# A two-layer graph attention kernel: graph 0's x and every x1 transposed centred only, head vectors spread as two-row pairs, new orders

**Profiler page.** The page is one execution under the profiler, slowest core; times in us unless marked ns, Lnnn a source line. Parts: engine busy times, 40 slices in busy tenths (PEclk is TensorE's granted clock), DMA queues, the critical chain, the costliest instruction groups (busy, mean ns, idle before and its releaser), DMA issues.

```text
span 140.0 us, 3015 instructions; the slowest of 8 cores (137.8 to 140.0 us)
## 1 busy us (share of the span) xinstructions
PE 133.0 (95%) x914; PEld 122.6 (88%) x914; DVE 117.4 (84%) x432; ACT 108.6 (78%) x296; POOL 28.4 (20%) x39
## 2 busy tenths in 40 slices
PE   7699899999999999999999999999999999999682
PEld 6178889989999999998999989999989989978481
DVE  0698399999999989899999599797989759998862
ACT  4044399999999999998989899968944387994760
POOL 2345604030197100002000000005033101135000
PEclk9999999999999999999999999999999999999998
DMA  4999876100000000000000000000000000000114
GB/s 113 208 300 311 201 93 81 51 2 0 2 0 5 0 0 0 5 0 2 5 2 0 0 0 5 0 0 0 0 5 0 2 2 0 5 0 0 75 75 150
DMA packets 5062, 5.95 MB, mean 43 GB/s; under 512 B 948, under 2 KB 3380, under 8 KB 5048
## 3 DMA queue, kind: packets, MB, share of 16 engines
q1 hardware_dynamic: 5040, 5.77, 17.1%
q10 hardware_dynamic: 8, 0.01, 0.0%
HBM read 4.73 MB, written 1.05 MB: 41 GB/s over the span
## 4 chain that ended last, share of the span: by engine, by line
PE 87%; DVE 5%; DMA 3%; issue 2%; ACT 1%; POOL 0%; POOLq 0%; DVEq 0%; ACTq 0%
PE ps L1466 41%; PE ps L1510 7%; PE ps L1580 7%; PE ps L1635 5%; PE ps L1538 5%; PE ps L1550 5%; PE ps L1656 4%; PE ps L1491 4%; DMA x_in<-in_x 3%; PE ps L1569 2%; PE ps L1679 2%; PE ps L1531 1%; PE ps L1650 1%; PE ps L1668 1%; DVE stats_x L1238 1%
## 5 line engine op out<-in xcount | busy, mean ns | idle before, releaser
L1466 PE MATMUL ps<-Wo_lo,cat_hi 128*128 128x258 f32 x64 | 18.5, 290 | 0.0
L1466 PE MATMUL ps<-Wo_hi,cat_hi 128*128 128x258 f32 x64 | 18.1, 283 | 0.0
L1466 PE MATMUL ps<-Wo_hi,cat_lo 128*128 128x258 f32 x64 | 18.1, 282 | 0.0
L968 ACT ACTIVATE work<-work,row_min_h 128x256 f32<-128x256 f32 x32 | 16.4, 538 | 0.4 <-DVE row_min_h L1262 0.4
L1002 ACT ACTIVATE work<-ps 128x512 f32<-128x512 f32 (+1 forms) x21 | 12.2, 581 | 4.2 <-PE ps L1538 3.0
L1303 DVE SCALAR_TENSOR_TENSOR work<-work,ps 128x512 f32<-128x512 f32 (+1 forms) x21 | 13.6, 653 | 0.9 <-ACT work L1008 0.8
L1466 PE MATMUL ps<-probsT_lo,val_hi 128*128 128x256 f32 x48 | 14.3, 298 | 0.0
L1262 DVE CUSTOM_DVE_ANT_0 work<-work,mask_first 128x256 f32<-128x256 f32 x36 | 13.6, 418 | 0.3 <-ACT work L961 0.3
L961 ACT ACTIVATE work<-ps,fcol_heads 128x256 f32<-128x256 f32 x32 | 13.4, 495 | 0.5 <-PE ps L1491 0.5
L1466 PE MATMUL ps<-probsT_hi,val_lo 128*128 128x256 f32 x48 | 13.4, 279 | 0.0
L1466 PE MATMUL ps<-probsT_hi,val_hi 128*128 128x256 f32 x48 | 13.4, 279 | 0.0
(11 more groups left out here) (152 smaller groups left out, 398.5 us busy)
## 6 DMA issues: line engine op xcount, KB each, us to landing
x_in<-in_x SPq DMA_DIRECT2D x4, 256.0 KB, 6.8
work<-in_L_gnn_W_heads SPq DMA_DIRECT2D x4, 256.0 KB, 5.4
work<-in_L_gnn_W_out SPq DMA_DIRECT2D x3, 256.0 KB, 7.5
out<-x_in SPq DMA_DIRECT2D x3, 256.0 KB, 2.0
adj_sb<-in_adj SPq DMA_DIRECT2D x1, 256.0 KB, 7.3
y_centred<-in_L_gnn_W_out SPq DMA_DIRECT2D x1, 256.0 KB, 9.3
late<-in_L_gnn_a_out SPq DMA_DIRECT2D x1, 256.0 KB, 9.4
Wu<-in_L_gnn_w SPq DMA_DIRECT2D x1, 256.0 KB, 8.1
```

Source lines behind the costliest of these rows:

```text
L968: nc.scalar.activation(probs_of(n, g)[:, m, :], probs_of(n, g)[:, m, :], ACT.Exp, scale=-1.0, bias=row_min[n][:, g, m:m + 1], accum_out=ro ...
L1466: ins = nc.tensor.matmul(out_ap, l, r, start=first and i == 0, stop=final and i == 2)
```

**Old kernel.**

- time, median of 3 runs: 141.52 us (140.79 to 141.75)
- span of the profiled execution, slowest core: 140.0 us
- spans of the 8 cores: 137.8 to 140.0 us
- PE busy: 133.0 us (95%)
- DVE busy: 117.4 us (84%)
- ACT busy: 108.6 us (78%)
- POOL busy: 28.4 us (20%)
- chain that ended last: PE 87%, DVE 5%, DMA 3%, issue 2%, ACT 1%

**Computes.**

```python
h = relu(layernorm(x))                        # per node, over 256 features
# four heads: Wh = h @ W[h];  f1 = Wh @ a[h, :256];  f2 = Wh @ a[h, 256:]
# e = leaky(f1[:, None] + f2[None, :]), masked by adj; head = elu(softmax(e) @ Wh)
# a fifth attention over the four heads' result with W_out, a_out, then elu
y = relu(out @ w1 + b1) @ w2 + b2 + out
x = x + layernorm(y) * gamma + beta           # called x1 below
h = relu(layernorm(x))
# last attention with W (256 x 128) and a, slope 0.2; result and h @ W side by side
x = x + concat([attention, h @ W], -1)
```

**Change tried.**

1. `a_heads` is written to row 0 and row 1 of each quarter of a cleared `a_rows` (two loads, each behind a memset). ScalarE rounds the block to fp32r (`high_a`), VectorE makes `a - high` of every row 0 and leaves row 1 of the pair at `a` (`split_a`, one scalar_tensor_tensor with a factor of -1 or 0 per row), and `spread_a` multiplies a pair of rows with ones in fp32r instead of one row in fp32.
2. Graph 0's x is centred only (`centre_x`), transposed and multiplied; `rstd` is applied where the products are copied out (`whole_keep`, `fcol_keep`).
3. Every x1 is centred only (`centre_x1`), and `rstd` is applied in `last_keep`.
4. `keep_clock` has four places with 7, 3, 1 and 5 products. The first three stand ahead of everything on TensorE in the order 1, 7, 3, and the group of 3 waits for x of graph 0. The group of 5 is now the last of TensorE's instructions.
5. The orders of all engines, the banks and the places of the transposed probabilities are new tables.

```diff
-IDLE_PRODUCTS = (5, 1, 5)
+IDLE_PRODUCTS = (7, 3, 1, 5)
 TENSOR = {
-    "keep_clock 0": (0,),
-    "spread_a 2": (1,),
-    "spread_a 1": (2,),
-    "spread_a 0": (3,),
-    "spread_a 3": (4,),
-    "turn_x m1": (5, None, None, None),
-    "keep_clock 1": (6,),
-    "whole 0 1": (7,),
-    "turn_x m0": (8, None, None, None),
-    "whole 1 1": (9,),
-    "whole 0 0": (10,),
-    "fcol": (11, None, None, None),
+    "keep_clock 2": (0,),
+    "keep_clock 0": (1,),
+    "keep_clock 1": (2,),
+    "turn_x m0": (3, None, None, None),
+    "spread_a 2": (4,),
+    "spread_a 0": (5,),
+    "spread_a 3": (6,),
+    "spread_a 1": (7,),
+    "turn_x m1": (8, None, None, None),
+    "whole 0 0": (9,),
+    "whole 0 1": (10,),
+    "whole 1 1": (11,),
+    "fcol": (12, None, None, None),
...
-    "keep_clock 2": (136,),
...
+    "keep_clock 3": (142,),
...
             load(x_in[0][:], graph_rows(x, 0), x_loaded[0])
+            sp.wait_ge(rows_cleared, 1)
+            load(a_rows[1:P:P // H, :], a_heads, loaded_a)
...
             def whole_keep(i, m):
 
+                act.wait_ge(*ln_rstd.half("rsqrt x", 0, m))
                 act.wait_ge(*whole_made.whole(f"whole {i} {m}", 0))
-                hi_copy(val_whole[:, m, 2 * i * D:2 * (i + 1) * D], bank(f"whole {i} {m}", 0), whole_kept)
+                nc.scalar.activation(val_whole[:, m, 2 * i * D:2 * (i + 1) * D], bank(f"whole {i} {m}", 0), ACT.Identity,
+                                     scale=rstd["x"][:, 0, m:m + 1]).then_inc(whole_kept.on["act"], 1)
...
+                act.wait_ge(*ln_rstd.half("rsqrt x1", g, m))
                 act.wait_ge(*last_made.whole(f"last_values {m}", g))
-                hi_copy(last_vals[g % 2][:, m, :], bank(f"last_values {m}", g)[:, 0:LW], last_kept)
-
+                nc.scalar.activation(last_vals[g % 2][:, m, :], bank(f"last_values {m}", g)[:, 0:LW], ACT.Identity,
+                                     scale=rstd["x1"][:, g, m:m + 1]).then_inc(last_kept.on["act"], 1)
+
+            def high_a():
+
+                act.wait_ge(loaded_a, 32)
+                hi_copy(a_part[:], a_rows[:], a_high)
+
+            act.wait_ge(rows_cleared, 1)
             load(a_rows[0:P:P // H, :], a_heads, loaded_a)
...
+            def split_a():
+
+                dve.wait_ge(*a_high.whole("high_a", 0))
+                nc.vector.scalar_tensor_tensor(out=a_split[:], in0=a_part[:].bitcast(F32), scalar=less_high[:, 0:1], in1=a_rows[:],
+                                               op0=ALU.mult, op1=ALU.add).then_inc(a_divided.on["dve"], 1)
+
...
+            def centre_x(g, m):
+
+                dve.wait_ge(*ln_chain.whole(ln_name("aggregate", "x", m), g))
+                dve.nop(nofuse=True)
+                nc.vector.tensor_scalar(xn[g % 2][:, m, :], x_in[g][:, m, :], moments["x"][:, g, m, 0:1], None,
+                                        ALU.subtract).then_inc(xn_done.on["dve"], 1)
...
-            def norm_x1(g, m=None):
+            def centre_x1(g, m=None):
 
                 if g >= 2:
                     for reached in h1T_turned.all("turn_x1", g - 2):
                         dve.wait_ge(*reached)
-                normalise(g, "x1", m, x1[g], x1n[g % 2], x1n_done)
+                dve.wait_ge(*ln_chain.whole(ln_name("aggregate", "x1", m), g))
+                dve.nop(nofuse=True)
+                for at in halves_of(m):
+                    nc.vector.tensor_scalar(x1n[g % 2][:, at, :], x1[g][:, at, :], moments["x1"][:, g, at, 0:1], None,
+                                            ALU.subtract).then_inc(x1n_done.on["dve"], 1)
...
             def keep_clock(i):
 
                 freed(pe, f"keep_clock {i}", 0)
+                if i == 1:
+                    pe.wait_ge(x_loaded[0], 16)
...
-                quarter = slice(P // H * h, P // H * h + 1)
+                pair = slice(P // H * h, P // H * h + 2)
                 freed(pe, f"spread_a {h}", 0)
-                pe.wait_ge(loaded_a, 16)
-                nc.tensor.matmul(bank(f"spread_a {h}", 0), ones[quarter, :], a_rows[quarter, :], start=True, stop=True
+                pe.wait_ge(*a_divided.whole("split_a", 0))
+                nc.tensor.matmul(bank(f"spread_a {h}", 0), ones[pair, :].bitcast(F32R), a_split[pair, :], start=True, stop=True
                                  ).then_inc(a_spread.on["pe"], 1)
```

More of the change, by code:

```diff
@@ new lines @@
+    "row h0": (17, 35, 49, 70),
+    "whole 1 0": (18,),
+    "values 2": (None, 19, 38, 65),
+    "values 0": (None, 20, 51, 59),
+    "values 5": (None, 21, 42, 63),
+    "values 3": (None, 22, 44, 64),
+    "values 1": (None, 23, 39, 69),
+    "turn h2": (24, 55, 73, 85),
+    "values 4": (None, 25, 37, 60),
+    "turn h1": (26, 40, 61, 93),
+    "attend h2": (28, 62, 79, 95),
+    "turn h3": (29, 43, 75, 91),
+    "attend h1": (32, 45, 67, 96),
+    "attend h3": (34, 46, 82, 99),
+    "turn h0": (36, 50, 66, 83),
@@ new lines @@
+    "attend h0": (41, 56, 74, 86),
+    "merge 1": (48, 78, 88, 102),
+    "merge 0": (52, 77, 89, 103),
+    "row merge": (58, 87, 92, 105),
+    "turn merge": (68, 90, 98, None),
+    "attend merge": (72, 94, 101, None),
+    "ffn_up": (81, 97, 104, None),
+    "ffn_down": (84, 100, 107, None),
+    "turn_x1": (106, 108, 122, None),
+    "turn merge m0": (None, None, None, 109),
+    "last_values 1": (110, 117, 126, 133),
+    "last_values 0": (111, 116, 125, 134),
+    "turn merge m1": (None, None, None, 112),
@@ new lines @@
+    "attend merge m0": (None, None, None, 113),
+    "row last": (114, 119, 129, 136),
+    "attend merge m1": (None, None, None, 115),
+    "ffn_up m0": (None, None, None, 118),
+    "ffn_up m1": (None, None, None, 120),
+    "ffn_down m0": (None, None, None, 121),
+    "ffn_down m1": (None, None, None, 123),
+    "turn last": (124, 128, 135, None),
+    "attend last": (127, 132, 137, None),
+    "turn_x1 m0": (None, None, None, 130),
+    "turn_x1 m1": (None, None, None, 131),
+    "turn last m0": (None, None, None, 138),
@@ L95 @@
+    "turn last m1": (None, None, None, 139),
+    "attend last m0": (None, None, None, 140),
+    "attend last m1": (None, None, None, 141),
+    "keep_clock 3": (142,),
 }
 SCALAR = {
[L97 to L100, removed]
+    "high_a": (0,),
+    "whole_x m0": (1, None, None, None),
+    "whole_x m1": (2, None, None, None),
+    "w_hi 0 1": (3,),
     "w_hi 1 1": (4,),
-    "w_hi 1 0": (5,),
-    "whole_keep 0 1": (6,),
@@ L156 @@
[L156 to L167, removed]
+    "x_hi": (None, 9, 30, 66),
@@ new lines @@
+    "scores h2": (10, 42, 67, 95),
+    "scores h1": (11, 31, 53, 89),
+    "exps h2": (12, 58, 74, 98),
+    "whole_keep 1 0": (13,),
+    "scores h0": (14, 39, 61, 87),
+    "scores h3": (15, 32, 71, 107),
+    "value_hi 0": (None, 16, 59, 83),
+    "value_hi 2": (None, 17, 45, 79),
+    "exps h1": (18, 35, 64, 100),
+    "exps h3": (19, 36, 76, 114),
+    "value_hi 5": (None, 20, 49, 77),
+    "value_hi 3": (None, 21, 57, 80),
+    "turn_hi h2": (22, 68, 92, 113),
+    "value_hi 1": (None, 23, 56, 110),
@@ new lines @@
+    "scale h3": (24, 43, None, 118),
+    "value_hi 4": (None, 25, 55, 88),
+    "turn_hi h1": (26, 41, 75, 123),
+    "exps h0": (27, 48, 69, 96),
+    "elu_exps h2": (28, 78, 103, 127),
+    "turn_hi h3": (29, 46, 93, 128),
+    "elu_exps h1": (33, 51, 90, 129),
+    "clip h2": (34, 82, 104, 133),
+    "turn_hi h0": (37, 60, 81, 109),
+    "split_hi h2": (38, 85, None, None),
+    "elu_exps h3": (40, 63, 108, 135),
+    "elu_exps h0": (44, 72, 91, 117),
+    "clip h0": (47, None, None, 119),
@@ new lines @@
+    "split_hi h0": (50, 86, 101, None),
+    "clip h1": (None, 52, None, 130),
+    "scale h0": (None, 54, None, None),
+    "merge_keep 1": (62, 102, 116, 138),
+    "merge_keep 0": (65, 97, 120, 141),
+    "scores merge": (70, 112, 122, 143),
+    "exps merge": (73, 115, 126, 144),
+    "turn_hi merge": (84, 121, 134, None),
+    "elu_exps merge": (94, 124, 137, None),
+    "clip merge": (99, 125, 139, None),
+    "split_hi h1": (None, None, 105, None),
+    "ffn_relu": (106, 132, 142, None),
@@ new lines @@
+    "clip h3": (None, None, 111, None),
+    "add_b2": (None, 131, 140, None),
+    "split_hi h3": (None, None, None, 136),
+    "x1_keep": (145, 148, 161, None),
+    "turn_hi merge m0": (None, None, None, 146),
+    "last_keep 1": (147, 155, 165, 170),
+    "last_keep 0": (149, 154, 164, 171),
+    "turn_hi merge m1": (None, None, None, 150),
+    "elu_exps merge m0": (None, None, None, 151),
+    "elu_exps merge m1": (None, None, None, 152),
+    "clip merge m1": (None, None, None, 153),
+    "scores last": (156, 158, 167, 173),
@@ L168 @@
+    "ffn_relu m0": (None, None, None, 157),
+    "ffn_relu m1": (None, None, None, 159),
+    "exps last": (160, 163, 169, 174),
+    "turn_hi last": (162, 166, 172, None),
+    "x1_keep m1": (None, None, None, 168),
+    "turn_hi last m0": (None, None, None, 175),
+    "turn_hi last m1": (None, None, None, 176),
 }
 VECTOR = {
[L170 to L178, removed]
```

(223 more changed lines are left out.)

333 lines of the change are left out of this document (42 added, 291 removed).

**Predicted.** TensorE was taken to bound the kernel, with gains only at its ends: 2.2 + 0.4 + 0.9 = 3.5 us, less 0.2 us for new orders, so 141.5 - 3.3 = 138.2 us, range 136.4 to 140.5.

**After the run.** Change in run time: +5.5%.

The changed kernel takes 149.41 us (median of 4 runs, 149.06 to 149.45) against 141.62 us for the kernel before: a ratio of 1.0552, interval 1.0517 to 1.0586. It is 7.8 us slower where 3.3 us less was forecast.

A forecast was written before the change was run, and what follows sets the result against it.

The forecast's parts named there:

- The middle is full on TensorE either way: Between the two ends: TensorE has no room, so the start's gain passes through, less 0.2 us lost to new orders.
- TensorE's 95%: From first real product to last graph: TensorE is busy 95% of the span, so gains lie at the two ends.
- The start: Graph 0's first 24 weight products: eight fillers, then three more, bring the fast rate forward, counted at 2.2 us gained.
- The split vectors and the spread: Start, ahead of the weight products: set against centring no longer waiting for GpSimd's 0.56 us power; net gain 0.4 us.
- The end: Last half of x1: centred only, it starts about 0.2 us after its mean; 0.9 us gained, all on the path.
- The rival named for the slower side: Fillers fail, later vectors delay folds, new orders cost TensorE some 0.8 us in each of four graphs: 143.8 us; slower 0.05.

**Why the prediction was wrong.**

**The main cause of the slowdown is that the new orders run GpSimd's subtractions for the low parts of the weights beside instructions of VectorE that read SBUF alone, which then wait for them.** With these subtractions cut to 8 columns of 256 in the changed kernel the time fell from 149.41 to 142.41 us; cut in the kernel before, it took 141.97 us against 141.30. In the profile of the changed kernel three instructions of VectorE at 42.8 to 46.9 us take 1.11, 1.41 and 1.39 us instead of 0.18, 0.42 and 0.42, TensorE then waits 2.67 us for a bank that VectorE frees behind them, and its products run at half the clock until 51.2 us.

The same held earlier: between 14.7 and 18.6 us GpSimd's subtractions for W_heads stood beside a subtraction of 16 columns on VectorE (1.18 us instead of 0.17). Cutting those for W_heads gained 1.05 us of the 7.0. At 27.9 us another for W_out stood beside a fold on VectorE that took 1.26 us instead of 0.42.

The Trainium skill, page "SBUF — State Buffer", section "Who interferes with whom", says that VectorE and GpSimd share one pair of ports as an exclusive lock, and that where a VectorE instruction with two SBUF inputs, or a copy, cast or tensor_scalar in a two-port mode, meets a GpSimd instruction that reads SBUF, the one that starts second waits for the whole of the other. The trace agrees: the mask op of the scores (two SBUF inputs) takes 1.41 us and the cast 1.39 us beside a subtraction, and the instructions with a PSUM operand beside one in the kernel before 0.68 us, as ever. It also agrees on who waits: the subtraction of 16 columns that started 0.02 us ahead of GpSimd's took 0.18 us, the one that started 0.11 us behind it 1.11 us.

Step by step:

- "The middle is full on TensorE either way, so I let the start's gain pass through, with 0.2 us more lost to new orders." This is the step that failed. It took TensorE's 95% as given, while VectorE was busy 5.00 us in every stretch of 5 us between 20 and 40 us of the kernel before and had no room. The orders decided whether it kept up: with the new arithmetic in the old orders, banks and fillers the kernel took 142.59 us, with the new ones 149.41 us. The 0.2 us put down for them was some 6.8 us.
- The start, counted at 2.2 us for the earlier fast rate: the mechanism was right, the size passed on was not. The first eight weight products took 1.89 instead of 3.75 us. Then TensorE waited for banks that VectorE's folds hold, and the first score rows started 1.1 us later than before on the average core (16.9 against 15.8 us). In the old orders eleven fillers instead of five brought five cores to 137.0 to 138.0 us (138.6 to 140.2 without them), but the kernel gained only 0.6 us, because on the other three, in the profiled execution, the clock fell again at 7.3 to 9.0 us.
- The split vectors and the spread, counted inside a gain of 0.4 us at the start: mis-sized. The route by load, rounding, subtraction and spread moved the spread from 4.23 to 6.45 us in the old orders, and the two-row spread cost 1.6 us by the ratios to the kernel before (142.59 us against 141.27 with it, 140.68 us against 141.14 without).
- The end, counted at 0.9 us: right in kind, about half in size. In the old orders, without the two-row spread, the last half of x1 was centred 0.49 us after its mean instead of normalised 1.06 us after, and the end came 0.5 us sooner after that mean; in the new orders it came 0.3 us sooner. Centring in both places gained 0.5 us in all (140.68 against 141.14 us).
- The rival named for the slower side (the new orders make TensorE wait 0.8 us in each graph, 143.8 us) had the right engine and the right table, but took the waits as spread evenly and left out two things that multiplied them: VectorE's waits for GpSimd, and the clock.

The clock's share: in the four runs of the changed kernel the cores with no low stretch took 143.8 and 144.0 us, those with one (mean clock 0.988) 144.3 to 146.0 us, those with two (0.976 or 0.977) 146.5 to 147.3 us, and those with three (0.965) 147.0 and 147.5 us. So one stretch goes with about 1.5 us, part of which may be the waits ahead of it. The profiled core with two took 147.3 us, so about 3 us of its 7.3 us over the kernel before (140.0 us) go with the clock, and some 4 us are there without it. The Trainium skill, page "TensorE: Matmul & The Clock Gate", section "Terms", puts the penalty at the throttled time times one minus the clock's share, here 3.41 × 0.5 = 1.7 us as an estimate. The spans agree with it within 0.3 us. Twelve useless products ahead of the 2.7 us wait, which halved it, removed the stretch behind it from all eight cores of the profiled execution.

**What to carry to other kernels.**

When instructions of VectorE are re-ordered, look at what GpSimd does in the same microseconds: beside a GpSimd subtraction put VectorE instructions that read PSUM, and keep mask, cast and scale ops that read SBUF alone for other times. No run here tried such a move by itself. An engine that is busy in every stretch has to be costed like the bottleneck, even if its share over the span is 84%. A wait of TensorE costs more than its length if the granted clock falls behind it, and with eight cores the slowest one decides, so fillers that help five cores and leave three with a wait gain little.

**What the runs showed of the hardware.**

- A VectorE instruction of 16 columns took 1.11 us, one of 256 columns 1.41 us and one of 512 columns 1.39 us beside GpSimd's subtractions: the time is that of the GpSimd instruction they wait for, not their own size.
- Behind a wait of TensorE of 2.7 us at 44 to 48 us the clock fell from 1.00 to 0.50 for 3.41 us on 7 of 8 cores; the eighth had the same wait and no low stretch. On core 2 of the changed kernel a wait of 1.89 us at 8.8 us had a low stretch from 11.5 us behind it, while 1.70 us on core 3, and 1.76 us with W_out's subtraction cut, had none. With the 2.7 us wait cut to 1.3 us by added products no core had the stretch. So the same wait can have a low stretch behind it or not.
- The clock records of the kernel before begin between 9.3 and 12.9 us, and on its slowest core two weight products still take 1.06 us together at 10.7 us, where eight take 1.89 us at 18.8 us. A granted clock of 1.00 in the windows view of the first microseconds was therefore no reading; the duration of one product was.
